# Starting a pairwise-feature kernel with its dense products and spreading the sparse towers

**Trace summary.** One profiled execution on the slowest core, in us unless ns is written; L12 is line 12 of the kernel. 1 busy time (PEld: TensorE's weight loads), 2 busy tenths in 40 slices (PEclk: granted clock), 3 DMA queues, 4 the chain that ended last, 5 costly groups with the idle time before them and its releaser, 6 DMA issues.

```text
span 1473.6 us, 16091 instructions
## 1 busy us (share of the span) xinstructions
PE 1429.7 (97%) x6246; PEld 1170.6 (79%) x6246; DVE 1221.6 (83%) x1068; ACT 395.3 (27%) x297; POOL 75.2 (5%) x67
## 2 busy tenths in 40 slices
PE   2789999999999999999999999999999999999999
PEld 1567888888888888888888888888888888888887
DVE  1867898888898888888888887988889888889894
ACT  1333223223222232222322222223222232222223
POOL 6860000000000000000000000000000000000000
PEclk9999999999999999999999999999999999999999
DMA  4424332422424333233332233322333323324320
GB/s 141 134 84 129 127 130 85 135 93 87 140 85 130 98 114 103 96 101 99 114 111 89 92 107 114 106 93 87 117 110 101 98 85 116 110 95 135 123 77 1
DMA packets 66337, 154.39 MB, mean 105 GB/s; under 512 B 11793, under 2 KB 11793, under 8 KB 66322
## 3 DMA queue, kind: packets, MB, share of 16 engines
q1 hardware_dynamic: 63070, 151.34, 32.5%
q0 software_dynamic: 1792, 1.84, 0.6%
q10 hardware_dynamic: 1460, 1.05, 0.3%
HBM read 153.14 MB, written 1.05 MB: 105 GB/s over the span
## 4 chain that ended last, share of the span: by engine, by line
PE 93%; POOL 5%; issue 2%; ACT 0%; DMA 0%; DVE 0%; POOLq 0%; DVEq 0%
PE psum L756 92%; POOL tower_in L359 5%; PE psum L738 0%; PE psum L747 0%; DMA tower_in<-in_L_rec_emb_tables,row 0%; POOLq L73 0%; ACT result L476 0%; PE psum L734 0%; PE psum L820 0%; POOL rank_i L341 0%; DVEq L508 0%; DVE tower_in_t L706 0%; ACT hidden L469 0%; ACT hidden L401 0%; POOL w L339 0%
## 5 line engine op out<-in xcount | busy, mean ns | idle before, releaser
L756 PE MATMUL psum<-x_head,w_head 128*128 128x512 f32 x2056 | 491.9, 389 | 2.9 <-ACT feat L407 2.1
L756 PE MATMUL psum<-x_head,w_tail 128*128 128x512 f32 x2056 | 491.7, 389 | 0.0
L756 PE MATMUL psum<-x_tail,w_head 128*128 128x512 f32 x2056 | 491.7, 389 | 0.0
L756 PEld LDWEIGHTS psum<-x_head,w_head 128*128 128x128 f32 x2056 | 385.7, 188 | 84.6 <-ACT feat L407 4.6
L756 PEld LDWEIGHTS psum<-x_head,w_tail 128*128 128x128 f32 x2056 | 385.9, 188 | 80.2
L756 PEld LDWEIGHTS psum<-x_tail,w_head 128*128 128x128 f32 x2056 | 385.9, 188 | 80.2
L431 ACT CAST w_head<-w_ij 128x1024 fp32r<-128x1024 f32 x129 | 135.0, 1047 | 990.5 <-PE psum L756 933.1
L606 DVE STREAM_SHUFFLE prod<-cur 128x1024 f32<-128x1024 f32 x254 | 332.0, 1359 | 0.0
L619 DVE TENSOR_TENSOR w_tail<-w_ij,w_head 128x1024 fp32r<-128x1024 f32 x129 | 157.7, 1222 | 192.5 <-ACT w_head L431 192.5
L624 DVE TENSOR_TENSOR x_tail<-prod,x_head 128x2048 fp32r<-128x2048 f32 x129 | 294.1, 2280 | 8.7 <-ACT x_head L433 8.7
L612 DVE TENSOR_TENSOR prod<-prod,cur 128x2048 f32<-128x2048 f32 x127 | 291.7, 2297 | 0.4
(11 more groups left out here) (49 smaller groups left out, 57.2 us busy)
## 6 DMA issues: line engine op xcount, KB each, us to landing
w_ij<-in_L_rec_pw SPq DMA_DIRECT2D x257, 256.0 KB
w_ji<-in_L_rec_pw SPq DMA_DIRECT2D x127, 512.0 KB
staged<-features_dram SPq DMA_DIRECT2D x16, 512.0 KB
staged<-features_dram SPq DMA_DIRECT2D x64, 128.0 KB
features_dram<-feat ACTq DMA_DIRECT2D x4, 256.0 KB, 3.1
tower_in<-in_L_rec_emb_tables,row POOLq DMA_INDIRECT x56, 3.4
w_ji<-in_L_rec_pw SPq DMA_DIRECT2D x1, 256.0 KB
w<-in_L_rec_sw SPq DMA_DIRECT2D x7, 8.0 KB, 2.4
```

Source lines behind the costliest of these rows:

```text
L756: return pe.matmul(psum[:, bank, :], w[:, parity, u, nt * P:(nt + 1) * P], x[:, parity, u, cols(h)], start=start, stop=stop)
```

**Timings so far.**

| | us |
|---|---|
| median of 3 runs | 1483.06 |
| lowest, highest | 1476.51, 1484.22 |
| span of the profiled execution (first to last instruction) | 1473.6 |
| TensorE busy | 1429.7 (97%) |
| VectorE busy | 1221.6 (83%) |
| ScalarE busy | 395.3 (27%) |
| GpSimd busy | 75.2 (5%) |

**Reference program.**

```python
dense_out = jnp.maximum(dense_features @ dw1 + db1, 0.0) @ dw2 + db2          # 1024 x 32
matches = sparse_features[:, :, None] == tokenizers[None, None, :]
idx = jnp.argmax(matches, axis=2)
gathered = emb_tables[jnp.arange(emb_tables.shape[0])[None, :], idx]          # 1024 x 7 x 64
h = jnp.maximum(jnp.einsum('bfe,feh->bfh', gathered, sw1) + sb1, 0.0)
sparse_out = jnp.einsum('bfh,fho->bfo', h, sw2) + sb2                         # 1024 x 7 x 32
concat = jnp.concatenate([dense_out, sparse_out.reshape(sparse_out.shape[0], -1)], axis=1)
outer = jnp.einsum('bi,bj->bij', concat, concat)
flattened = outer.reshape(concat.shape[0], -1)                                # 1024 x 65536
logits = jnp.maximum(flattened @ pw1 + pb1, 0.0) @ pw2 + pb2
return jax.nn.sigmoid(logits).squeeze()
```

**Modification.** The dense tower is computed by itself, four quarter-size matmuls after two transposes. Its 32 features alone give step 0 (pairs of dense features), which is made in four quarters (tile, half of the batch), over six banks first. Sparse feature 0 is then transposed and run alone in the two remaining banks, which take their part of step 0 after it. Step 1 begins the first block of 64 features (dense and feature 0). The other six sparse features form three pairs. Four banks are closed and parked after step 4, and the three pairs run between the products of step 5. The pairs inside 32 features become single steps, so the tail rounds are fewer; the step count stays at 129. Feature rows are loaded into three buffers in turn and used there, with no copy. The loops of VectorE, ScalarE and the DMA-issuing engine are unrolled, TensorE's stays.

```diff
+    ROUNDS = [(INNER, 0, 0, 1), (BLOCK, 32, 0, 4), (INNER, 0, 1, 1)]
+    ROUNDS += [(BLOCK, 32, z, 4) for z in range(1, C // 64)]
+    for k in range(4):
+        ROUNDS += [(GROUP, 64, k, 8), (INNER, 0, 2 + k, 1)]
+    for k in range(4):
+        ROUNDS += [(GROUP, 128, k, 16)] + [(INNER, 0, 6 + k, 1)] * (k < 2)
+    ROUNDS += [(GROUP, 8, 0, 4), (GROUP, 4, 0, 2), (GROUP, 2, 0, 1), (SQUARES, 0, 0, 1), (PAIRS, 1, 0, 1)]
...
+    CLOSE_STEP = 4
+    TOWER_STEP = CLOSE_STEP + 1
...
 # GpSimd
+            load_weights(pool, 0)
...
             pool.wait_ge(rows_ready, 1)
-            for f in range(F):
+            for j in range(BT // NH):
+                for h in range(NH):
+                    t = tile_at(h, j)
+                    pool.indirect_dma_start(
+                        out=first_in[:, 2 * j + h, :], out_offset=None, in_=emb_rows,
+                        in_offset=bass.IndirectOffsetOnAxis(ap=row[:, t, 0:1], axis=0),
+                    ).then_inc(first_gathered, 16)
+            for f in range(1, F):
                 for t in range(BT):
                     pool.indirect_dma_start(
-                        out=tower_in[:, t, f + 1, :], out_offset=None, in_=emb_rows,
+                        out=tower_in[:, t, f - 1, :], out_offset=None, in_=emb_rows,
                         in_offset=bass.IndirectOffsetOnAxis(ap=row[:, t, f:f + 1], axis=0),
-                    ).then_inc(gathered[(f + 1) // 2], 16)
+                    ).then_inc(gathered[(f - 1) // 2], 16)
...
 # VectorE
+            dve.wait_ge(dense_transposed, 1)
+            v.tensor_copy(dense_t[:].rearrange("p a n -> p (a n)"), psum[:, 0, 0:2 * P]).then_inc(dense_t_ready, 1)
...
             dve.wait_ge(bad_summed, 1)
-            v.tensor_copy(bad_count[:], psum[0:1, 0, 0:1]).then_inc(bad_ready, 1)
+            v.tensor_copy(bad_count[:], psum[0:1, 7, 0:1]).then_inc(bad_ready, 1)
...
             v.tensor_tensor(row[:], found[:], table_start[:], ALU.add).then_inc(rows_ready, 1)
...
-            def start_round(r):
-
-                dve.wait_ge(staged_loaded, r * ST_DMAS)
-                v.tensor_copy(cur[:].rearrange("p a n -> p (a n)"), staged[:].rearrange("p a n -> p (a n)")
-                              ).then_inc(staged_free, 1)
...
+            sum_weights(0)
+            early_product(0)
+            early_product(1)
+            weight_tails(0)
+            early_product(2)
+            early_product(3)
+            for n in range(4):
+                early_tails(n)
...
+            sum_weights(1)
+            spread_lower(1)
+            dve.wait_ge(first_lane_ready, NH)
+            multiply(1)
+            for s in range(2, STEPS):
+                if has_sum(s):
+                    sum_weights(s)
+                weight_tails(s - 1)
...
+                    spread_lower(s)
+                    product_tails(s - 1)
+                multiply(s)
...
 # TensorE, after the dense tower
+            EVEN, ODD = (0, 2, 4), (1, 3, 5)
+            pe.wait_ge(w_head_ready, 1)
+            pe.wait_ge(early_head, 1)
+            for bank in EVEN:
+                product(bank, 0, 0, 0, start=True)
...
+            pe.wait_ge(first_gathered, BT * 16)
+            for j in range(4):
+                ins = pe.transpose(psum[:, 6, j * P:(j + 1) * P],
+                                   first_in[:, 2 * j:2 * j + 2, :].rearrange("p t e -> p (t e)"), ident[:])
...
+            for bank in (6, 7):
+                pe.wait_ge(first_lane_ready, bank - 5)
+                for u in range(2):
+                    for term in range(3):
+                        ins = product(bank, term, 0, u, start=u == 0 and term == 0)
+            ins.then_inc(steps_done, 1)
...
+            def transposes(p):
+                pe.wait_ge(gathered[p], 2 * BT * 16)
...
+            low = [(term, u, bank) for term in range(3) for u in range(2) for bank in range(4)]
+            transposes(0)
+            transposes(1)
+            for term, u, bank in low[0:4]:
+                product(bank, term, parity, u)
+            layer1(0)
...
+            for term, u, bank in low[11:14]:
+                product(bank, term, parity, u)
+            transposes(2)
+            for term, u, bank in low[14:18]:
+                product(bank, term, parity, u)
+            layer1(2)
+            for term, u, bank in low[18:22]:
+                product(bank, term, parity, u)
+            layer2(2)
+            for term, u, bank in low[22:24]:
+                product(bank, term, parity, u)
+            for bank in (6, 7, 4, 5):
+                pe.wait_ge(feat_ready, {6: 3, 7: 4, 4: 5, 5: 6}[bank])
+                for term in range(3):
+                    for u in range(2):
+                        ins = product(bank, term, parity, u, start=term == 0 and u == 0)
+            ins.then_inc(steps_done, 1)
```

More of the change, by code:

```diff
@@ L45, in rec_kernel @@
     NT = N_HID // P
[L46 to L65, removed]
+    N_PAIRS = (F - 1) // 2
+    D_PAD = 32
+    assert E == sw1.shape[2] == dw1.shape[1] and 2 * E == P and C == 2 * P and dw2.shape[1] == S_OUT == 32
+    assert NT * NH == 8 and BT * P == B and BT == 8 and D_DENSE <= D_PAD
+    INNER, BLOCK, GROUP, SQUARES, PAIRS = "inner", "block", "group", "squares", "pairs"
+    ROUNDS = [(INNER, 0, 0, 1), (BLOCK, 32, 0, 4), (INNER, 0, 1, 1)]
[5 more added lines that the diff above has]
+    ROUNDS += [(GROUP, 8, 0, 4), (GROUP, 4, 0, 2), (GROUP, 2, 0, 1), (SQUARES, 0, 0, 1), (PAIRS, 1, 0, 1)]
+    STEP_ROUND = [r for r, (_, _, _, n) in enumerate(ROUNDS) for _ in range(n)]
+    FIRST = [STEP_ROUND.index(r) for r in range(len(ROUNDS))]
+    STEPS = len(STEP_ROUND)
+    LAST = STEPS - 1
+    SQUARE_STEP = LAST - 1
+    assert STEPS == 129 and ROUNDS[STEP_ROUND[SQUARE_STEP]][0] == SQUARES
+    CLOSE_STEP = 4
+    TOWER_STEP = CLOSE_STEP + 1
     W_RING = 4
@@ L194, in rec_kernel, with w_dmas, w_count, w_sem @@
         result_stored = sem("result_stored")
[L196 to L205, removed]
+        def w_dmas(s):
+            kind = ROUNDS[STEP_ROUND[s]][0]
+            return {INNER: 4, SQUARES: 2, PAIRS: 2}.get(kind, 3)
+        def w_count(s):
+            return 16 * sum(w_dmas(n) for n in range(s % W_RING, s + 1, W_RING) if n > 0)
+        def w_sem(s):
+            return w_loaded[s % W_RING] if s > 0 else w0_loaded
+        def row_dmas(r):
+            kind, m, _k, _n = ROUNDS[r]
+            if r < 2:
+                return 0
+            if kind in (SQUARES, PAIRS):
+                return 2
+            return 2 if kind in (INNER, BLOCK) or m == 128 else 5
+        def row_count(r):
+            return 16 * sum(row_dmas(n) for n in range(r + 1) if buffer_of(n) == buffer_of(r))
+        def has_sum(s):
+            return ROUNDS[STEP_ROUND[s]][0] != SQUARES
+        def sum_count(s):
+            return sum(has_sum(n) for n in range(s + 1))
+        def has_spread(s):
+            return ROUNDS[STEP_ROUND[s]][0] in (INNER, BLOCK, GROUP)
+        def spread_count(s):
+            return sum(has_spread(n) for n in range(1, s + 1))
+        def lower_at(s):
+            r = STEP_ROUND[s]
+            kind, m, k, n = ROUNDS[r]
+            first = {BLOCK: 0, GROUP: k * 2 * n}.get(kind, 0)
+            return first + 2 * (s - FIRST[r])
+        def lanes(kind, m, upper, lower):
+            if kind == BLOCK:
                 return [[upper, 32], [8 * lower, 4]]
@@ L222, in feat_rows @@
[L222 to L243, removed]
@@ new lines, in feat_rows, with load_rows @@
+        def feat_rows(first, pattern):
+            return bass.AP(c_dram, first * B, [[s * B, n] for s, n in pattern] + [[1, B]])
+        def load_rows(eng, r):
+            kind, m, k, _n = ROUNDS[r]
+            b = buffer_of(r)
+            if kind == INNER:
+                eng.dma_start(rows[:, b, 0, :], feat_rows(32 * k + 16, [[1, 16], [0, 8]])).then_inc(rows_loaded[b], 16)
+                eng.dma_start(rows[:, b, 1, :], feat_rows(32 * k, [[0, 4], [1, 32]])).then_inc(rows_loaded[b], 16)
+            elif kind == SQUARES:
+                for u in range(2):
+                    eng.dma_start(rows[:, b, u, :], feat_rows(P * u, [[1, P]])).then_inc(rows_loaded[b], 16)
+            elif kind == PAIRS:
+                for u in range(2):
+                    eng.dma_start(rows[:, b, u, :], feat_rows(1 - u, [[2, P]])).then_inc(rows_loaded[b], 16)
+            else:
+                first = k * 64 if kind == BLOCK else 0
+                eng.dma_start(rows[:, b, 0, :], feat_rows(first + m, lanes(kind, m, 1, 0))).then_inc(rows_loaded[b], 16)
+                if kind == BLOCK or m == 128:
+                    eng.dma_start(rows[:, b, 1, :], feat_rows(first if kind == BLOCK else k * 32, [[0, 4], [1, 32]])
+                                  ).then_inc(rows_loaded[b], 16)
+                    return
+                for q in range(4):
+                    if m == 64:
+                        lower = feat_rows(k * 16, [[1, 16], [128, 2]])
+                    else:
```

(188 more changed lines are left out.)

651 lines of the change are left out of this document (331 added, 320 removed).

**Predicted.** TensorE was taken to bound the kernel, waiting for GpSimd where the change acts. Of a possible 27 us at the head, waiting for the last gather left 11 us: 1,472 us predicted, range 1,459 to 1,482.

**Effect.** Faster: a run takes 0.79% less time than it did.

The changed kernel took 1,463.5 us (median of 20 runs, 1,458.15 to 1,475.76); the kernel before, in 20 runs, took 1,476.88 us (1,471.16 to 1,484.22). The ratio is 0.9921, with a 95% interval of 0.9900 to 0.9943: 0.8% faster. The profiled execution's span went from 1,473.6 to 1,456.9 us, by 16.7 us; its own time was 1,458.62 us, the fourth shortest of the 20. By the medians the gain is 13.4 us; five of the 20 runs took 1,473.8 to 1,475.8 us, and no trace shows why.

The account below looks back on a forecast made before the run.

Parts of the forecast that it names:

- only the head could move: All 6,168 TensorE products keep their rate; only the kernel's start changes, measured by the start of step 6, 135.1 us before.
- shadow of the gathers: Head of the kernel: dense rows free step 0 from the first gathers; step 1 at about 42 us, step 5 about 85.
- The limit of step 5: Inside step 5: the third pair needs all 56 gathers, so TensorE waits some 10 us; step 6 begins near 124 us.
- 27 us to gain: Start of step 6 if only the freed head counted: near 108 us, 27 us earlier; 11 us of it expected.
- The gathers' term: GpSimd in the head: about 15 gathers by 37 us, 41 more at 1.8 us, last landing near 111 us.
- idle VectorE: Late in the head: the gathers were to go somewhat quicker than 1.8 us each once VectorE idles.

**Why the prediction was right, and where its steps were wrong.**

**The time and the direction came out as forecast.** 1,472 us with a range of 1,459 to 1,482 was predicted, 11 us less than the 1,483.06 us of the three runs known then, with a chance of 0.64 for a gain of over 0.5%; the kernel took 1,463.5 us, 0.8% less than the 1,476.88 us of 20 runs. That the saving came so near (13.4 us by the medians, 16.7 us in the traces) is partly luck: the forecast held step 5 back by the last gather, too long, and left out the path that set its end, which happened to end only 1.3 us after the rest of step 5.

**Main cause of the gain: the first products no longer stand behind 24 gathers.** The prediction said that only the head could move, and that steps 0 to 4 would start out of the shadow of the gathers. That is what happened: step 5 starts at 85.4 us (85 was estimated), step 1 at 41.8 us (42 was estimated), and step 6 at 118.4 instead of 135.1 us, 16.7 us earlier, which is the whole difference of the spans. The test: with one wait put back, so that step 0 again stands behind 24 gathers, step 1 started at 65.8 us (64.6 in the kernel before), step 6 at 143.9 us, and the time was 1,484.95 us, 1.0055 (1.0032 to 1.0077) of the kernel before. The gain was gone, with everything else of the change in place. The rival, that the interleaved towers, the uncopied rows or the unrolled loops bring the gain by themselves, falls by that; the products' rate is 0.2267 us in both kernels. What the uncopied rows and the unrolled loops add to it was not measured alone. With the towers of step 5 in one block, step 6 started 8.1 us later in the trace and the time was 4.9 us longer by the medians (a ratio of 0.9956, 0.9927 to 0.9985, whose interval overlaps the changed kernel's, 0.9900 to 0.9943), so by the trace interleaving keeps part of the front's gain from being given back.

**Dense products first are the smaller part of it.** With step 0 held until the first feature's 8 gathers, but not for 24, the time was 1,465.0 us, 1.5 us above the changed kernel by the medians (8.0 us by the spans of the traced executions). Held for 24 it was 1,484.95 us. So most of the gain is that steps 0 to 4 no longer wait for the other 16 gathers. The pair of towers that needs these moved with them and was not moved alone.

**The limit of step 5 was named wrongly.** The prediction had 27 us to gain, and let the last gather take 16 of them: landing near 111 us, a wait of some 10 us, step 6 near 124 us. The gather landed at 102.8 us and the wait was 4.7 us; what TensorE did after it in step 5 took 14.3 us, where 12.7 were assumed. And it isn't what sets step 6: with the last pair's 16 gathers left out, step 6 started at 118.2 us, as with them, and TensorE waited 7.96 us for the cast of step 6 instead. What sets it is a path that the prediction didn't follow: step 6 needs features of the first pair, whose tower is only made in step 5, and they go to memory (2.99 us) and back (11.97 us), then through the shuffle, the multiplication (2.30 us) and the cast (1.91 us). When step 5 came 6.0 us later, with the 8 gathers awaited first, step 6 came 5.7 us later. The gathers stand close to it: with rows that were there early, the chain ran through the last gather and step 6 started at 119.6 us. Taking either hold away alone did not bring step 6 forward by more than 0.2 us, and the ratios, 0.9907 (0.9877 to 0.9936) and 0.9883 (0.9847 to 0.9918), cannot be told from the changed kernel's 0.9921.

**The gathers' term was mis-sized.** About 15 by 37 us and 1.8 us each for the other 41 were assumed: 37 + 41 x 1.8 = 110.8 us, so the 111 us took nothing off for an idle VectorE, though the forecast named it. 19 had started by 37 us: beside the small operations of step 0 they took 0.94 to 1.63 us each. The 23 from 42.9 to 83.1 us, beside a busy VectorE, came every 1.8 us as assumed. But the last 12, from 84.3 us on, came every 1.25 us, beside a VectorE that waited for the rows from 80.7 to 111.3 us, while the prediction let it idle only later. The rows are not the only reason for that idle time: with rows that were there early VectorE still stood still for 25.28 us, until ScalarE cast the weights of step 6, and the last gather landed only 1.6 us later, at 104.4 us.

**What stays open.** With both holds taken away (rows that were there early, and the last pair's gathers left out) four runs took 1,450.1, 1,450.5, 1,461.0 and 1,461.0 us. In the traced one, at 1,461.0 us, three gathers stood for 7.6, 7.6 and 9.8 us behind VectorE and step 6 started at 120.9 us. That such gathers also make the changed kernel's runs differ (1,458.2 to 1,475.8 us) was not shown: its traced execution has none over 2.3 us.

**What to carry to other kernels.**

When a kernel starts with gathers, ask which steps need which of them, and let the products run that need the fewest; here putting back the wait for 24 gathers took the whole gain away. After such a move, follow the first step that needs new data back through every store, load and cast, beside the engine that looks slow: here a path of 23 us, from the store of the features to the cast, set the start of step 6, and taking away the last gathers did not move it. If two holds end that close together, taking away one does not show its worth; an experiment on both has to, and here even that left two outcomes 10 us apart.

**What the runs showed of the hardware.**

**A gather can stand on GpSimd through several VectorE operations in a row.** A gather on GpSimd takes 0.94 to 0.95 us beside an idle VectorE and mostly 1.9 us beside a busy one. In the traced execution without either hold three gathers took 7.61, 7.62 and 9.84 us. Each began within 0.1 us of the first of four or (the third) five VectorE operations with two SBUF inputs, which followed each other without a gap, and ended 0.8 us after the last of them: twice beside the next shuffle, which has one SBUF input, once beside an idle VectorE. With the rows early, and with the first 8 gathers awaited, one gather of 6.48 and one of 6.49 us began in the same way and ended within the fourth operation. Why these stood there, when most gathers beside the same operations take 1.9 us or less, is not shown. The Trainium skill, page "SBUF — State Buffer", section "Who interferes with whom", says that a VectorE instruction with two SBUF inputs contends with a GpSimd instruction that reads SBUF. The trace agrees (7.61 us against 0.95 us; a gather reads its row numbers from SBUF). The same section of the Trainium skill infers that `tensor_tensor`, which these operations are, leaves descriptor generation alone; whether it was that or the reading of the row numbers that stood, no run here shows.

**Idle time ahead of step 6 cost clock.** With the last pair's gathers left out, TensorE did no matmul for 7.96 us ahead of step 6; the granted clock was 0.56 in the next 6 us (near the lower of the two levels, 1.2 GHz), and the 5,880 products took 1,335.45 us instead of 1,333.08 us. The kernels that awaited the first 8 and the first 24 gathers waited 7.50 and 7.68 us there, and the same products took 1,335.44 and 1,335.43 us. The changed kernel, which waited 1.28 us, had a clock of 1.00 in the 6 us from 118 us on.
